# Order of first transfers, and the last head group of the second attention in halves of queries

### What is the reference?

```python
x = x + _layernorm(_L0_attn_ref(_layernorm(x), Wq, Wk, Wv, Wo))
x = x + _layernorm(_L0_ffn_ref(_layernorm(x), ...))
x = x + _layernorm(_L1_attn_ref(_layernorm(x), w_Q, w_K, w_V))
x = x + _layernorm(_L1_ffn_ref(_layernorm(x), ...))

def _L1_attn_ref(x, w_Q, w_K, w_V):
    ...
    scores = jnp.einsum('bhtd,bhsd->bhts', q, k) / jnp.sqrt(HD)
    probs = jax.nn.softmax(scores, axis=-1)
    attn = jnp.einsum('bhts,bhsd->bhtd', probs, v)
```

### What was edited?

Stage a: the four transfers of `wo` are issued first and those of expert 0 after the second half of the key and query rows; two of the key rows' transfers move from SyncE's queue to ScalarE's; the copies of the values from PSUM (`v0`) move from ScalarE to VectorE. Stage c: the last group's shift goes to bank 3, behind the last tile of the group before it, and the last group's scores take the banks in another order. The last group's value products are split in two halves of the queries, the first in bank 7 and the second in bank 2, and each half is copied out when it is done. The first group's transposes back move two quads forward and the others follow, into banks 0, 1, 0, and 1 and 0 for the last group. The statistics of the norm behind stage c follow each half's normalisation.

```diff
@@ the order and the banks of the scores
-    if _q % QUADS == QUADS - 1 and _q + 1 < NQ * QUADS:
+    if _q % QUADS == QUADS - 1 and _q // QUADS + 1 < NQ - 1:
         SCORES.append(("shift", _q // QUADS + 1))
     SCORES.append(("exp", 4 * _q + 3))
+    if _q == (NQ - 1) * QUADS - 1:
+        SCORES.append(("shift", NQ - 1))
...
-    _bank = (6, 3, 4, 5)[_entry[1] % 4] if _entry[0] == "exp" and _entry[1] >= LAST else (6, 4, 5)[_i % 3]
+    if _entry == ("shift", NQ - 1):
+        _bank = 3
+    elif _entry[0] == "exp" and _entry[1] >= LAST:
+        _bank = (4, 5, 6, 3)[_entry[1] % 4]
+    else:
+        _bank = (6, 4, 5)[_i % 3]
...
+LAST_BANKS = (7, 2)
+BACK_BANKS = (0, 1, 0)
+LAST_BACK = (1, 0)
@@ sync
-            def key_rows(half):
+            def key_rows(half, tiles=range(2)):
...
-                    for s in range(2):
+                    for s in tiles:
...
-            expert(0)
-            key_rows(0)
-            query_rows(1, 0, (1,))
-            key_rows(1)
-            query_rows(1, 1)
             for s in range(2):
                 for par in range(2):
                     sp.dma_start(
                         wo[64 * s:64 * s + 64].rearrange("p h (m q) c -> p h m q c", q=2)[:, :, :, par, :],
                         io["wo"][64 * par:64 * par + 64].rearrange("p (h x m) c -> p h x m c", h=2, x=2)[:, :, s]
                     ).then_inc(wo_in, 16)
+            key_rows(0)
+            query_rows(1, 0, (1,))
+            key_rows(1, (1,))
+            query_rows(1, 1)
+            expert(0)
             expert(1)
@@ tensor
+            def last_values(first):
+
+                kb = first % TILES // 4
+                for h, bank in enumerate(LAST_BANKS):
+                    for m in range(first, first + 4):
+                        g = m % 4
+                        if h == 0:
+                            pe.wait_ge(c_exp, m + 1)
+                        ins = pe.matmul(ps[32 * g:32 * g + D1 + 1, bank, columns(h)], vs[:, kb, 4 * (NQ - 1) + g, :],
+                                        pt1[:, m % PRING, columns(h)], start=(kb == 0), stop=(kb == NB - 1),
+                                        skip_group_check=True)
+                        if h:
+                            ins.then_inc(c_pv, 1)
+                    if h == 0 and kb == NB - 1:
+                        ins.then_inc(c_half, 1)
...
+                if m >= LAST:
+                    if g == 0:
+                        last_values(m)
+                    return
@@ c_back
-                        bank, col = n, i * P
+                        bank, col = BACK_BANKS[n], i * P
+                        if i == 0 and n == 2:
+                            pe.wait_ge(c_att, 1)
...
-                        bank, col = i // 2, i % 2 * P
+                        bank, col = LAST_BACK[i // 2], i % 2 * P
...
-                            pe.wait_ge(c_att, i // 2 + 1)
+                            pe.wait_ge(c_att, i // 2 + 2)
@@ the loop over quads
-                early = 3 if n < NQ - 1 else 4
+                early = 3 if q < LAST // 4 - 1 else 4
...
+                if q == LAST // 4 - 1:
+                    pe.wait_ge(c_nm, NQ * STEPS - 1)
+                    c_back(0)
                 if q % QUADS == QUADS - 1 and n + 1 < NQ:
                     c_with_maxima(n + 1)
...
                 if NQ * QUADS - 3 <= q < NQ * QUADS - 1:
-                    c_back(q - (NQ * QUADS - 3))
-            c_back(NQ - 2)
+                    c_back(q - (NQ * QUADS - 4))
@@ scalar
-            def a_first_queries():
+            def a_first_rows():
 
                 for r in range(2):
                     act.wait_ge(a_turned[1], r + 1)
                     act.dma_start(q64[HALF * r:HALF * r + HALF, 0, :], oab[0:HALF, 1, r, :]).then_inc(a_q_in[0], 16)
+                act.wait_ge(a_turned[0], 2)
+                for r in range(2):
+                    act.dma_start(k64[HALF * r:HALF * r + HALF, 1, :],
+                                  oab[2 * HALF:3 * HALF, 0, r, :]).then_inc(a_k_in[1], 16)
...
-            for half in range(2):
-                act.wait_ge(a_v_ps, half + 1)
-                act.activation(v0[:, 2 * half:2 * half + 2, :].rearrange("p t c -> p (t c)"), ps[:, 6 + half, :],
-                               ACT.Copy).then_inc(a_v, 1)
-            a_first_queries()
+            a_first_rows()
@@ vector
-                if k != "a":
+                if k == "b":
                     dve.wait_ge(centred, "abcd".index(k))
                     norm_stats(0, tile, ready)
...
+            for half in range(2):
+                dve.wait_ge(a_v_ps, half + 1)
+                dve.tensor_copy(v0[:, 2 * half:2 * half + 2, :].rearrange("p t c -> p (t c)"),
+                                ps[:, 6 + half, :]).then_inc(a_v, 1)
             a_maxima(0)
...
-                c_normalise(n, n, slice(0, NB)).then_inc(c_att, 1)
-            dve.wait_ge(c_pv, NQ * TILES)
+                c_normalise(n, BACK_BANKS[n], slice(0, NB)).then_inc(c_att, 1)
             for h in range(2):
-                dve.tensor_copy(zt[:, NQ - 1, columns(h)], ps[:, 7, columns(h)]).then_inc(c_z, 1)
+                if h:
+                    dve.wait_ge(c_pv, NQ * TILES)
+                else:
+                    dve.wait_ge(c_half, 1)
+                dve.tensor_copy(zt[:, NQ - 1, columns(h)], ps[:, LAST_BANKS[h], columns(h)]).then_inc(c_z, 1)
+            dve.wait_ge(centred, "abcd".index("c"))
             for h, half in enumerate(HALVES):
                 dve.wait_ge(c_zt, NQ + h)
-                link(c_normalise(NQ - 1, h, half))
+                link(c_normalise(NQ - 1, LAST_BACK[h], half))
+                norm_stats(0, lambda t: att[:, t, :], halves=(h,))
             norm_seam("c", "d", lambda t: att[:, t, :])
```

More of the change, by code:

```diff
@@ L254, in sandwich_kernel @@
         c_s2, c_exp, c_pv, c_z, c_zt, c_att = (sem(n) for n in ("c_s2", "c_exp", "c_pv", "c_z", "c_zt", "c_att"))
+        c_half = sem("c_half")
         def k_copied(n):
```

### What did one profiled run look like?

How to read it: one execution, slowest core, us unless ns; L and a number is a source line. 1 busy time by engine, 2 the same in 40 slices (tenths; PEclk the granted TensorE clock), 3 DMA queues, 4 the chain that set the end, 5 groups by cost and what they waited for, 6 DMA issues and landing times.

```text
span 283.4 us, 4895 instructions; the slowest of 8 cores (281.8 to 283.4 us)
## 1 busy us (share of the span) xinstructions
PE 264.0 (93%) x1711; PEld 178.3 (63%) x1716; DVE 189.5 (67%) x431; ACT 183.8 (65%) x375; POOL 115.9 (41%) x104
## 2 busy tenths in 40 slices
PE   6997899999999898999999989999999989799992
PEld 2674677677767655888888845454545443398682
DVE  3654566665666566596867685899989613819866
ACT  2248677777677632998888605957676676189730
POOL 5589999999940014010009049970000000504001
PEclk9799999999999999999999999999999999999998
DMA  6535786940000570002630000000000000000001
GB/s 149 166 93 106 183 217 154 243 107 2 3 0 3 90 208 1 2 0 78 149 76 0 0 0 2 0 0 0 2 0 0 5 0 0 0 2 0 0 2 37
DMA packets 11486, 14.74 MB, mean 52 GB/s; under 512 B 2835, under 2 KB 5293, under 8 KB 11462
## 3 DMA queue, kind: packets, MB, share of 16 engines
q1 hardware_dynamic: 11334, 14.24, 20.2%
q0 software_dynamic: 32, 0.07, 0.2%
q10 hardware_dynamic: 96, 0.13, 0.2%
HBM read 11.52 MB, written 0.28 MB: 42 GB/s over the span
## 4 chain that ended last, share of the span: by engine, by line
PE 63%; ACT 11%; DVE 11%; issue 4%; SPq 3%; DMA 3%; POOL 3%; ACTq 0%; DVEq 0%; POOLq 0%
PE ps L588 9%; PE ps L590 8%; PE ps L589 8%; PE ps L941 6%; PE ps L702 6%; PE ps L952 6%; PE ps L689 5%; ACT pb L1092 5%; PE ps L911 4%; ACT kst L1188 3%; ACT ptt L1102 3%; DVE st L1250 2%; PE ps L667 2%; DMA wo<-wo 2%; PE ps L576 2%
## 5 line engine op out<-in xcount | busy, mean ns | idle before, releaser
L443 POOL TENSOR_TENSOR rstd<-mv,neghalf 128x2 f32<-128x2 f32 x16 | 11.4, 712 | 108.5 <-DVE mv L1259 107.8
L1092 ACT ACTIVATE pb<-ps,nm 128x256 f32<-128x256 f32 (+2 forms) x64 | 33.4, 527 | 20.2 <-DVE nm L1343 20.2
L1343 DVE TENSOR_REDUCE nm<-ps 128x2 f32<-128x512 f32 (+3 forms) x32 | 25.6, 822 | 29.3 <-PE ps L667 26.8
L1452 DVE TENSOR_TENSOR hidl<-hid,hidh 128x1024 fp32r<-128x1024 f32 x26 | 31.5, 1224 | 19.7 <-ACT hidh L1158 19.5
L1212 ACT ACTIVATE pt<-ps 128x512 f32<-128x512 f32 x64 | 34.2, 599 | 15.8 <-PE ps L941 14.8
L1563 DVE TENSOR_REDUCE nm<-ps 128x2 f32<-128x1024 f32 x32 | 38.2, 1221 | 4.3 <-PE ps L911 4.0
L576 PE MATMUL ps<-still 128*128 128x512 bf16 x85 | 25.1, 410 | 4.7 <-DVE mv L1259 2.4
L1158 ACT ACTIVATE hidh<-hid 128x1024 fp32r<-128x1024 f32 x26 | 27.6, 1061 | 0.8
L1102 ACT ACTIVATE ptt<-ps 128x384 f32<-128x384 f32 (+1 forms) x48 | 25.1, 529 | 3.6 <-PE ps L689 2.6
L1154 ACT ACTIVATE hid<-ps,f0b 128x512 f32<-128x512 f32 x36 | 23.1, 680 | 4.2 <-PE ps L590 4.2
L702 PE MATMUL ps<-ptt,v 128*64 128x128 f32 x320 | 22.8, 280 | 1.9 <-ACT ptt L1102 0.9
(11 more groups left out here) (257 smaller groups left out, 587.0 us busy)
## 6 DMA issues: line engine op xcount, KB each, us to landing
f0w<-f0w SPq DMA_DIRECT2D x12, 256.0 KB, 4.9
f1w<-f1w SPq DMA_DIRECT2D x8, 256.0 KB, 7.5
combb<-rows SPq DMA_DIRECT2D x8, 256.0 KB, 5.3
q<-oab SPq DMA_DIRECT2D x30, 64.0 KB, 2.7
f0w_late<-f0w SPq DMA_DIRECT2D x6, 256.0 KB, 6.5
k<-oab SPq DMA_DIRECT2D x8, 64.0 KB, 2.0
wo<-wo SPq DMA_DIRECT2D x4, 128.0 KB, 4.1
x<-x SPq DMA_DIRECT2D x2, 128.0 KB, 2.2
```

The costliest lines, as they stand in the source:

```text
L1092: act.activation(pb[:, n % 3, s, c], ps[:, s_bank(n, s), c], ACT.Exp, bias=nm[:, n % 4, k:k + 1], accum_out=sums[:, n % 8, k:k + 1]).then_ ...
L1452: dve.tensor_tensor(hidl[:, e % 2, two, :], hid[:, e % 2, two, :], hidh[:, e % 2, two, :].bitcast(F32), ALU.subtract).then_inc(f_lo[k], 1)
```

### How fast was the old version?

| | |
|---|---|
| time, median of 3 runs | 285.23 us (285.07 to 285.61) |
| profiled execution, its own time | 285.21 us |
| span of its slowest core (of 8: 281.8 to 283.4) | 283.4 us |
| mean granted TensorE clock, by core | 0.990 to 0.995 |
| PE busy (matmul) | 264.0 us, 93% |
| DVE busy | 189.5 us, 67% |
| ACT busy | 183.8 us, 65% |
| POOL busy | 115.9 us, 41% |
| chain that ended last | PE 63%, ACT 11%, DVE 11%, issue 4%, SPq 3%, DMA 3%, POOL 3% |

### Faster or slower?

The edit hardly moved the run time (-0.39%).

The changed kernel takes 284.6 us (median of 18 runs, 283.9 us at best) where the kernel before takes 285.53 us in 18 runs beside it. The ratio is 0.9961, with a 95% interval of 0.9951 to 0.9970, so it is faster by 0.39%, or 1.1 us of 285.5; the two medians lie 0.93 us apart. One of the 18 runs of the changed kernel (313.6 us, the four cores of one die at granted clocks of 0.82 to 0.91) and two of the 35 of the kernel before that stand beside the experiments (316 us) are slow runs and are left out of ratios and means.

The account below looks back on a forecast made before the run. The prediction took TensorE's waits on transfers in the first attention and ScalarE's starving at the second's group boundary as limits: 285.2 - 0.7 - 0.5 = 284.0 us, range 283.2 to 284.9.

Parts of the forecast that it names:

- the first attention: Stage a: earlier weights, keys and queries shorten its waits on transfers, and its chain of units keeps the shift; 0.7 us.
- the second: Second attention: 0.6 us at the last group's start and some 0.1 us from the norm, less 0.2 us; nets 0.5 us.
- the group boundary: Second attention, around 227 us: ScalarE idles 1.24 and 0.65 us; last group's scores could start at about 227.3 us, gaining 0.6 us.
- two waits for transfers: First attention, TensorE: 0.84 us for projection weights before the first output product, 0.99 us for the fourth unit's query rows.
- The prediction's own caution: Fourth unit's scores, first attention: they need the second unit's exponentials, so only some 0.3 us of 0.99 us can go.
- The late weights: First unit's output product: starts only at 31.11 us after waiting 0.84 us; issued ahead of the keys, weights land long before.
- The halved value products: Last group of the second attention: twice the weight loads, charged 0.05 us a quad, 0.2 us over four quads.
- The strongest rival: Halved products' loads run one after another, 1.4 us a quad instead of 1.04; 286.1 us; chance of slower 0.07.
- The early copy: Last group's first half copied out early: gains little, because TensorE still runs the second half and its filler first.
- The norm's statistics by halves: Norm behind the second attention: the finer order of its halves gives some 0.1 us.

Follow-up runs that it names:

- the first part of the change alone: The kernel before with stage a's edits only; median 285.32 us, ratio 0.9981 (0.9962 to 1.0).
- the second part alone: The kernel before with every edit of stage c and none of stage a; median 285.19 us, ratio 0.9979 (0.9961 to 0.9998).

### Why was the prediction right in its time, and wrong in where most of the gain comes from?

The prediction was 284.0 us, with 283.2 to 284.9 us as its range, and faster at 0.80. The change measured 284.6 us, 0.39% (1.1 us) under the kernel before; the forecast was 1.2 us. The prediction wanted 0.7 us from the first attention and 0.5 us net from the second. The runs gave some 0.3 to 0.45 us and 0.8 us. The sum is near because the two parts missed on opposite sides, which is luck.

**The main cause, the group boundary: forecast 0.6 us, measured 0.65 us.** The prediction read that ScalarE starves around the start of the last head group of the second attention, and proposed to issue the last tile's scores ahead of the group's shift (the step that adds the row maxima to its queries) and to give the shift a bank outside the ring of three. With the score ahead of the shift, and the shift in a bank of its own, the last group's scores start 4.90 us behind the value products of two quads earlier, where it was 5.55 us. All cores of the kernels with these edits have 4.88 to 4.90 us, and all of those without them 5.55 to 5.57 us. With the order, the banks and the sooner transposes put back together, and the rest of the change kept, the stretch from the end of the first attention to stage d took 140.56 to 140.67 us on the eight cores where it had taken 139.84 to 140.02 us, 0.65 us more in the mean. Nothing behind it gives the gain back: from the last group's scores to the last exponential it is 9.69 us before and 9.72 us after. The gain is TensorE's idle time: between those value products and the last group's scores it stood idle for 1.08 us before, 0.78 us of it behind one of ScalarE's exponentials, and for 0.22 us after, while its work there grew by 0.21 us. Which of the edits put back together brings how much is not shown.

**The first attention: forecast 0.7 us on every core, measured nothing on most cores; this is the step that failed.** The prediction took two waits for transfers out of the slowest core's timeline, 0.99 us for the query rows and 0.84 us for the output weights, as if every core had them and as if the stage kept their shift. Six of the eight cores had no wait for the weights before: their first attention took 86.53 to 86.57 us, and the two others' 87.20 and 87.44 us. With the first part of the change alone all eight took 86.52 to 86.56 us. The gain is an average over executions and cores: 0.29 us on the mean core (95% interval 0.15 to 0.43) and 0.45 us on the slowest core of an execution (0.10 to 0.80), and since the slowest core sets the time, it is the second number that counts. The 0.99 us was misread as well: on the changed kernel the pause is still 0.85 us and ends with ScalarE's exponentials, so a wait named after a transfer held only 0.14 us that an earlier transfer could take away. The prediction's own caution, that only some 0.3 us of it could go, was still too much. Nor does what such a pause adds reach the end of the stage: with only the output weights moved forward, four cores paused for 1.19 to 1.35 us ahead of the fourth unit's scores and four for 0.85 or 0.86 us, and all eight took 86.53 to 86.61 us.

**The late weights do reach the end of the stage where they occur.** On the slowest core before, the output product came 1.0 us late against cores without the wait (13.05 us against 12.04 us behind the first scores), and the stage ended 0.9 us late; the other core that waited for the weights had it 0.76 us late and ended 0.66 us late. So from the output product on the stage keeps a shift, as the prediction said. What it had wrong is on how many cores there was one, and that a pause ahead of the fourth unit's scores would shift it as well. Moving only the output weights ahead of the first expert's removed the wait on all eight cores of its profile; its time (ratio 0.9992, 0.9980 to 1.0004) is too close to the kernel before to say how much of the first part's gain in time is theirs.

**The halved value products: forecast a cost of 0.2 us, measured none.** The change issues sixteen value products of 256 queries a quad where it was eight of 512, with twice the weight loads. A quad takes 1.05 us in both forms, and with whole products put back into the changed kernel the stretch from the end of the first attention to stage d took 139.80 to 140.01 us against 139.84 to 140.02 us. The strongest rival, weight loads one after another at 88 ns each, falls: the sixteen loads of a quad are spread over 0.55 us in the trace, inside the products' 1.05 us. The Trainium skill ("TensorE: Matmul & The Clock Gate", "Part 3: Packing small matmuls — row/col tiling") says that products at different tile positions of the array run concurrently; the trace agrees, with sixteen records of 379 ns each (their ends are modelled) inside 1.05 us.

**The early copy: forecast little, measured nothing.** The copy of the first half starts 0.42 us sooner, and the reciprocal that needs it at the same place (2.15 us behind the table load against 2.14 us with whole products), since TensorE's filler products still stand between the value products and the transposes.

**The norm's statistics by halves: forecast 0.1 us, measured 0.12 us.** From the first reciprocal of the last group to stage d it is 6.45 us before and 6.33 us after, and 6.32 us also with whole products. The four kernels with this order have 6.32 to 6.34 us there on every core and the three without it 6.44 to 6.45 us, but no run takes it out alone. In the changed kernel's trace GpSimd's power for the first half runs from 241.48 to 242.19 us, beside the second half's normalisation, and VectorE asks for it at 242.61 us.

**Left open.** With the second attention's edits alone the stretch from the end of the first attention to stage d took 140.21 to 140.36 us, 0.3 us longer than with the whole change. One VectorE instruction, the last group's first reciprocal, came 0.35 us later on all eight cores, behind the same transposes. The second attention's code is the same in both kernels. A fetch of 8 KB of instructions starts 0.65 to 0.94 us behind the late instruction on every core of that run, and in no other kernel near there, which makes it a candidate; where the time is has been shown, why has not. Because of it the second part alone shortened the stretch by 0.5 us, and not by the 0.8 us that it takes off in the whole change.

### What carries over to other kernels?

- Before counting a wait for a transfer as a gain, look for it on all cores: one that stands on the slowest core may be absent on six of eight, and is then worth only what it adds to the slowest core of an execution. Then see whether cores with the wait end the stage later than cores without it.
- At a boundary between groups, look at which work of the old group stands behind the new group's serial step (here the shift of the queries). Issuing the old group's last scores first, and giving the serial step a buffer outside the ring, adds no work and here, together with sooner transposes, gained 0.65 us of TensorE's 1.08 us of idle time.
- Judge a change of under 1% by the length of stretches that start behind the noisy part, core by core. They agreed within 0.2 us here, where the interval of a ratio from twelve executions was 0.2% (0.5 us) to either side.

### What did the runs show of the hardware that was not expected?

The start is the noisy part. The first attention's first scores came between 17.55 and 18.93 us in the kernel before and between 18.01 and 19.82 us in the profile after; across the other kernels it was 17.34 to 20.02 us, in kernels of either form. In the mean of eight cores it was 18.41 us before, 18.82 us after and 17.99 to 18.91 us in the others, so one profile each does not tell whether the earlier weights delay it. The granted clock often goes with it. These are the windows of core 4 before, the earliest, and of core 6 after, the latest (granted clock third from the end):

```profile
9.00:12.00 3.00, 2.84 (x12) 1.65 (x11) 2.23 (x3) 1.46 (x3) 2.40 (x2) 1.00 0.64 201
12.00:15.00 3.00, 2.71 (x14) 2.35 (x15) 2.97 (x4) 0.36 (x1) 3.00 (x4) 1.00 0.00 0
```

```profile
9.00:12.00 3.00, 3.00 (x9) 1.98 (x9) 1.06 (x3) 2.03 (x5) 1.48 (x2) 0.50 1.04 240
12.00:15.00 3.00, 3.00 (x10) 1.88 (x9) 2.40 (x3) 0.00 (x0) 2.35 (x3) 0.62 0.04 7
```

The first core kept the full 2.4 GHz; the second was at the lower level, 1.2 GHz, through the first window and part of the second, and began its scores 2.3 us later. All other cores of both profiles lie between, with a granted clock of 0.50 to 0.67 in the first window. The DMA engines were busier on the late core too (1.04 against 0.64), and the clock is not all of it: with only the output weights moved forward, core 6 had a granted clock of 1.00 in both windows, a DMA share of 1.11 and 0.70, and its first scores at 19.42 us:

```profile
9.00:12.00 3.00, 2.09 (x8) 1.14 (x8) 0.32 (x1) 1.15 (x2) 0.60 (x1) 1.00 1.11 238
12.00:15.00 3.00, 1.88 (x7) 1.34 (x8) 2.35 (x3) 0.42 (x1) 2.60 (x3) 1.00 0.70 183
```

The lower clock also shows after a long wait in mid-kernel: on the core that waited 1.82 us for its query rows, TensorE was busy for 0.18 us of the 2 us window and the granted clock was 0.74 and 0.61 in the two windows behind it, part of the time at the lower level. That core's first attention took 88.36 us, 1.8 us over the cores without a wait, though its fourth unit's scores came only 1.0 us late (8.52 us against 7.56 us behind the first scores on core 5 of the same run): behind them the first value products took 1.55 us, against 0.88 us on that core, and the transposes 1.96 us against 1.09 us, at the lower clock.
